# First layer of a four-layer gated stack: the coarse cosine by an absolute value, GpSimd's totals first, the scaling a round later

### What does this kernel compute?

```python
scores = jnp.einsum('bthd,bghd->bhtg', Q, K) / np.sqrt(DH)
topv, topi = jax.lax.top_k(scores, K_TOP)          # K_TOP = 32, 4 heads, 154 keys
probs = jax.nn.softmax(topv, axis=-1)
...
attn_mean = attn.mean(axis=1)
c_t = jnp.einsum('btg,bgd->btd', attn_mean, V)
...
def s4d(x, log_dt, A_re, A_im, C_re, C_im, D_skip):
    dtA = dt[:, None] * A
    dC = C * (jnp.exp(dtA) - 1.0) / A
    powers = jnp.exp(dtA[:, :, None] * jnp.arange(L))
    K = 2.0 * jnp.einsum('dn,dnl->dl', dC, powers).real
    ...
y = s4d(x, ...)
y = y * (1.0 + mod_gate * scale_out) + mod_gate * shift_out
```

### Which lines change?

Before, VectorE reduced the coarse phase twice, once with an offset of a quarter turn for the cosine. After it, only the sine's phase is reduced; ScalarE takes its absolute value and makes the cosine as a sine of a quarter turn less that. The signal to ScalarE moves from round 2 to round 1. In `leave`, GpSimd subtracts the totals ahead of the exponentials, each with its own waits. VectorE scales the inverse transform's result one round later.

```diff
                         act.wait_ge(state_dve, 3)
+                        nc.scalar.activation(ccos[:], csin[:], ACT.Abs).then_inc(abs_done, 1)
+                        act.wait_ge(abs_done, 1)
                         nc.scalar.activation(csin[:], csin[:], ACT.Sin, scale=-TWO_PI).then_inc(state_act, 1)
                         nc.scalar.activation(ccos[:], ccos[:], ACT.Sin, scale=-TWO_PI, bias=quarter_rad).then_inc(state_act, 1)
...
                     if g == 1:
                         dve.wait_ge(state_pool, 1)
-                        step(reduced(csin[:], coarse[:], cang[:], 0.0))
-                    if g == 2:
-                        reduced(ccos[:], coarse[:], cang[:], 0.25).then_inc(state_dve, 1)
+                        reduced(csin[:], coarse[:], cang[:], 0.0).then_inc(state_dve, 1)
...
-                    b = blocks_at(g, 16)
+                    b = blocks_at(g, 17)
                     if b is not None:
                         dve.wait_ge(y_ready, b + 1)
...
                 def leave(i):
                     pool.wait_ge(e_rest_done, i + 1)
+                    if i >= 2:
+                        pool.wait_ge(inverse_done, i - 1)
+                    pool.tensor_tensor(total[:, i % 2, :], t_all[:, i % 2, :], t_rest[:, i % 2, :], ALU.subtract).then_inc(total_done, 1)
                     if i:
                         pool.wait_ge(prob_done, i)
                     pool.tensor_tensor(left[:], e_all[:], e_rest[:], ALU.subtract).then_inc(left_done, 1)
-                    if i >= 2:
-                        pool.wait_ge(inverse_done, i - 1)
-                    pool.tensor_tensor(total[:, i % 2, :], t_all[:, i % 2, :], t_rest[:, i % 2, :], ALU.subtract).then_inc(total_done, 1)
```

More of the change, by code:

```diff
@@ L2237, in layer0_attention @@
                  "u_done", "yr_done", "z_done", "less1_done", "less2_done", "state_pool", "x_added", "den_ready", "gains_ready",
-                 "bias_scaled", "gain_scaled", "first_out", "c2_ready", "csin_scaled", "z_laid")
+                 "bias_scaled", "gain_scaled", "first_out", "c2_ready", "csin_scaled", "z_laid", "abs_done")
         (qk_in, vf_in, bias_in, masks_in, params_in, tables_in, ff_in, bias_laid, k_out, kern_in,
@@ L2247, in layer0_attention @@
          u_done, yr_done, z_done, less1_done, less2_done, state_pool, x_added, den_ready, gains_ready,
-         bias_scaled, gain_scaled, first_out, c2_ready, csin_scaled, z_laid) = (sem(n) for n in names)
+         bias_scaled, gain_scaled, first_out, c2_ready, csin_scaled, z_laid, abs_done) = (sem(n) for n in names)
         off_part, off_part_rad, quarter_rad, sign = (consts[:, n:n + 1] for n in range(4))
```

### What does the profiler show before the change?

The page is one execution under the profiler, slowest core; times in us unless marked ns, Lnnn a source line. Parts: engine busy times, 40 slices in busy tenths (PEclk is TensorE's granted clock), DMA queues, the critical chain, the costliest instruction groups (busy, mean ns, idle before and its releaser), DMA issues. The chain is left out here.

```text
span 1873.8 us, 27774 instructions
## 1 busy us (share of the span) xinstructions
PE 1671.6 (89%) x9298; PEld 1278.4 (68%) x9298; DVE 1238.5 (66%) x3492; ACT 841.6 (45%) x2015; POOL 327.2 (17%) x323
## 2 busy tenths in 40 slices
PE   5287884689799998899989999998999999989998
PEld 2175562467666665899976666665899999956564
DVE  6978765467466634378757667665788888855553
ACT  3755553355454443466644333223433333355443
POOL 4676560220100000044442000000000000010000
PEclk8588997699999998999999999998999999999999
DMA  3000000000588993000137537631000100021121
GB/s 110 1 13 1 1 1 17 1 30 1 132 157 154 158 150 89 6 1 2 49 119 152 135 74 144 109 88 41 24 2 1 24 1 2 1 91 40 41 40 40
DMA packets 58294, 104.91 MB, mean 56 GB/s; under 512 B 9375, under 2 KB 13447, under 8 KB 58152
## 3 DMA queue, kind: packets, MB, share of 16 engines
q1 hardware_dynamic: 57048, 101.89, 24.9%
q10 hardware_dynamic: 1104, 1.24, 0.3%
HBM read 100.68 MB, written 2.42 MB: 55 GB/s over the span
## 5 line engine op out<-in xcount | busy, mean ns | idle before, releaser
L767 PE MATMUL L_ffn_ps_acc<-L_ffn_hidden,L_ffn_down 128*128 128x512 f32 x640 | 325.8, 593 | 0.8 <-DVE L_ffn_hidden L904 0.4
L1292 ACT ACTIVATE L_xattn_prob<-L_xattn_ps_s,L_xattn_less 128x154 f32<-128x154 f32 (+1 forms) x384 | 195.0, 517 | 272.4 <-DVE L_xattn_less L1331 272.2
L1258 PE MATMUL L_xattn_ps_o<-L_xattn_values,L_xattn_probT 128*128 128x128 f32 (+1 forms) x1920 | 245.8, 275 | 0.5 <-DVE x_tokens L1379 0.5
L1258 PEld LDWEIGHTS L_xattn_ps_o<-L_xattn_values,L_xattn_probT 128*128 128x128 f32 (+1 forms) x1920 | 229.4, 192 | 0.8 <-issue 0.7
L1331 DVE TENSOR_REDUCE L_xattn_less<-L_xattn_ps_s 128x1 f32<-128x616 f32 (+1 forms) x192 | 153.3, 799 | 89.1 <-PE L_xattn_ps_s L263 86.5
L261 PE MATMUL L_ffn_ps_h<-L_ffn_x_high,L_ffn_up_high 128*128 128x512 f32 x224 | 152.8, 682 | 5.4 <-POOL L_ffn_up_low L695 5.4
L888 DVE TENSOR_TENSOR L_ffn_gated<-L_ffn_middle,L_ffn_ps_h 128x512 f32<-128x512 f32 x132 | 90.6, 686 | 96.1 <-PE L_ffn_ps_h L263 56.2
L904 DVE TENSOR_TENSOR L_ffn_hidden<-L_ffn_middle,L_ffn_share 128x512 f32<-128x512 f32 x128 | 88.9, 709 | 97.4 <-ACT L_ffn_middle L837 79.7
L261 PE MATMUL L_ffn_ps_h<-L_ffn_x_high_odd,L_ffn_up_high 128*128 128x512 f32 x224 | 152.3, 680 | 0.0
L830 ACT ACTIVATE L_ffn_middle<-L_ffn_ps_h 128x512 f32<-128x512 f32 x132 | 77.8, 598 | 164.7 <-PE L_ffn_ps_h L263 162.7
L767 PEld LDWEIGHTS L_ffn_ps_acc<-L_ffn_hidden,L_ffn_down 128*128 128x128 f32 x640 | 118.2, 189 | 32.0 <-issue 4.9
(11 more groups left out here) (539 smaller groups left out, 3617.1 us busy)
## 6 DMA issues: line engine op xcount, KB each, us to landing
L_ffn_share<-L_ffn_shares SPq DMA_DIRECT2D x64, 512.0 KB, 11.4
L_ffn_share_rest<-L_ffn_shares SPq DMA_DIRECT2D x64, 512.0 KB, 17.2
L_ffn_share<-L_ffn_shares SPq DMA_DIRECT2D x32, 256.0 KB, 3.7
L_ffn_up<-L_ffn_ups SPq DMA_DIRECT2D x14, 512.0 KB, 5.7
L_ffn_down<-L_ffn_downs SPq DMA_DIRECT2D x6, 512.0 KB, 10.6
L_ffn_down<-L_ffn_downs SPq DMA_DIRECT2D x8, 256.0 KB, 5.3
l_cos<-dft_cos SPq DMA_DIRECT2D x1, 1024.0 KB, 5.4
l_sin<-dft_sin SPq DMA_DIRECT2D x1, 1024.0 KB, 7.4
```

Of the source, the lines that this page charges most:

```text
L767: pe.matmul(ps_acc[:], down(c), hidden[:, n % HIDDEN, :], start=(c == 0), stop=(c == N - 1 and kind != "gelu")).then_inc(hid_used, 1)
L1258: mm = pe.matmul(ps_o[:, 0:DIM], probT[0:rows, n % 2, c, :], values[0:rows, base + c, :], start=(G == 1 or u == 0) and c == 0, stop=(G == ...
L1292: ins = nc.scalar.activation(out, scores, ACT.Exp, bias=less[:, n % 2, g:g + 1], accum_out=total[:, n % 2, g:g + 1])
```

### How fast was the old version?

| | |
|---|---|
| median of 3 runs | 1873.73 us |
| the profiled execution: time, span | 1875.76 us, 1873.8 us |
| stretch 37 to 263 us (the 64 rounds) | 226.0 us |
| there VectorE (DVE) busy | 187.01 us |
| there GpSimd (POOL) busy | 156.87 us |
| there ScalarE (ACT) busy | 138.58 us |
| there TensorE (PE) busy, granted clock | 161.45 us, 0.82 of full |

### Faster or slower?

The kernel now needs 0.55% less time.

The changed kernel took 1863.35 us (median of 5 runs, 1862.66 to 1867.2) against 1874.42 us before, measured side by side: a ratio of 0.9945, 95% interval 0.993 to 0.996. Timed once more it gave 0.995 (0.9935 to 0.9965). The change is faster by about 10 us, inside the predicted range and 1 us from the predicted time. The profiled execution took 1867.2 us with a span of 1865.2 us, 3.9 us over the median; its times are read only against marks inside the first layer.

A forecast was written before the change was run, and what follows sets the result against it. The prediction took VectorE to set the pace in the first layer. Its terms, 4 + 2.5 + 2.7 = 9.2 us of gain, led to 1864.5 us, with 1857 to 1870.5 expected.

The forecast's parts named there:

- 4 for the cosine: First layer, VectorE: removing two 128x2048 operations frees 6.0 us; some 2 go back beside GpSimd, 4 remain.
- 2.5 for the totals: VectorE's three waits for totals: totals ahead of differences come 1.48 us sooner, up to 4.4 us; 2 to 3 remain.
- 2.7 for the scaling: VectorE's two waits for the inverse transform: scaling a round later hides up to 1.97 us each; 2.5 to 3 counted.
- gave 2 back: VectorE's fine phases would run beside GpSimd, at 1.94 us per 1,024 columns against 1.23 alone, losing some 2 us.
- ScalarE's part: ScalarE, first layer: takes an absolute value before its two sines while waiting for VectorE, still finishing about 2 us sooner.
- a place where a gain is lost: VectorE's first gain from earlier totals is eaten by the wait for the state kernel's transfer behind it.
- later waits for ScalarE would take part of the scaling's gain: VectorE's scaling a round later hides up to 3.9 us; later waits for ScalarE leave 2.5 to 3.
- The prediction's strongest way to the slower side: First layer: freed VectorE runs into ScalarE and TensorE chains; later scaling delays GpSimd's mask 2 us in two blocks: 1876 us.

### Why the time fell, and why the prediction's sum was right for the wrong terms

The forecast was 1864.5 us from 1873.73, a gain of 9.2 us made of 4 for the cosine, 2.5 for the totals and 2.7 for the scaling. The time measured was 1863.35 us, a gain of about 10. The total was right and the cosine's gain real, but the terms were not right: that the sum came within 1 us is luck in part.

**The main cause is the cosine.** The change took a second reduction of the coarse phases, two operations over 128x2048, out of VectorE's string of work in the first layer, where they filled 49.48 to 55.43 us. With the cosine changed and the other two parts as before, the kernel took 0.9968 of the time before (0.9958 to 0.9979), 6.0 us less. With the other two parts alone it took 1.0005 (0.9993 to 1.0016), no less. In all five profiles that have the new cosine, VectorE came to its first product with the coarse cosines, in round 8, 6.4 to 8.3 us sooner after the first round.

**The cosine's term was mis-sized, 4 us for about 6.** The prediction took the 6 us of the removed operations and gave 2 back, because the next operations, the fine phases, would run beside GpSimd's work at 1.94 us per 1,024 columns instead of 1.23. That loss did not come. The four fine phases of round 4 took 3.8 us before and in all five profiles, for GpSimd was waiting for ScalarE's exponentials during most of them. Those of round 5 had been lengthened already before the change, to 7.1 us, and took 5.0 to 6.4 us after it; in four of the five profiles up to 1.4 us of that came back at small operations just behind them. So the removed reduction was worth its full 6.1 us at round 8, and the shifted overlap gave 0.3 to 2.2 us more instead of taking 2. The lengthening itself is real. With GpSimd's additions moved out of these rounds in the kernel before, 1.86 and 2.17 us became 0.74 and 1.23, and VectorE came to round 8's product 3.1 us sooner. The step that failed was to charge the new overlap as a loss without taking off the overlap that the same operations already paid for. Its price was no rate either: the 3.88 us of the reduction that it was read from were 1.73 us until GpSimd's instruction under way had ended, and 2.15 us of work.

**ScalarE's part was right.** The prediction had ScalarE make the absolute value while it would have waited for VectorE, and still finish about 2 us sooner. The absolute value was 1.89 us, as long as a sine of the same size, and the two sines were done 19.4 us after the first round instead of 21.7. The Trainium skill, "ScalarE: Activation LUTs", in its section on table sets, says that cheap functions such as the absolute value are in every set; the trace agrees, for between the absolute value at 53.25 us and the two sines behind it no table was loaded.

**The totals and the scaling brought nothing when run alone.** Each did what was foreseen locally: totals 1.45 us sooner, and a round of VectorE's work in front of the scaling. Together, without the new cosine, they took 9.3 us from two waits of VectorE, and the waits for the state kernel's transfer, for TensorE's transposes and for ScalarE's deviations grew by 7.3 us; the layer's end moved by 0.6 us. The prediction named the transfer as a place where a gain is lost, and said that later waits for ScalarE would take part of the scaling's gain. It stopped there. The wait for the transposes was in the same list of waits with 1.9 us, and rose to 4.8; a fourth wait for the totals, 1.5 us, lay behind the window of that list. What these later waits end on had hardly moved: behind the transfer VectorE went on 85.8 us after the first round, 86.0 before, and behind the first transposes at 168.7 and 168.6. So a wait shortened upstream came back downstream. The prediction's strongest way to the slower side had VectorE run into ScalarE and TensorE in this manner and lose time besides; for these two parts alone the running in is what came, without the loss.

**A rival explanation fell.** In the changed kernel TensorE's transforms and scores of a later block ran at a granted clock of 0.50 to 0.55 and took 1.9 us instead of 1.0, just where the gains vanished. So it seemed that the clock had eaten them. Matmuls whose results nobody reads, put into TensorE's idle time there, kept the clock up, and the layer ended at 261.7 us from its first round, 2.0 us sooner. But with the same matmuls and neither totals nor scaling it ended at 260.2 us. From the inversion of the fifth tile's totals on, both kernels gained the same on the one before, 3.7 and 3.8 us. The clock costs time here whatever VectorE's waits are; it is no reason why those two parts gave nothing.

**What stays open.** 6.0 us for the cosine alone and nothing for the rest make 6, while the whole measured 10.3 us the first time and 9.4 the second. The intervals of both measurements overlap that of the cosine alone. Whether the totals and the scaling add something once the cosine is changed was not settled; with the unread matmuls in both kernels, the cosine alone came to 0.9945 of the time before (0.993 to 0.9961) and the whole change to 0.994 (0.9925 to 0.9956), which shows no gain clear of the noise. Chance can make such a gap: two kernels that both have the cosine alone, and are the same code up to the fifth tile's totals, were 4.9 and 7.9 us ahead of the kernel before at that mark, and three that have all of the change up to there 6.6 to 8.3. Nearly all of the 3.0 us come from TensorE's clock, which behind the same idle time of 1.9 us was 0.50 in one execution and 1.00 in the other. From the first layer's end to the last instruction, in code that no kernel changed, it was 1564.2 us before, and 1562.0 and 1558.8 us in the two profiles of the whole change. How often each kernel meets the slow stretch, one profile for each can't tell.

### What carries over to other kernels?

When work is taken out of the engine that sets the pace, work out anew what its next operations will overlap with, and take off what they were stretched by before: only the difference counts. Here the price of such an overlap was the rest of the instruction that was under way on the other engine, so look at what will be under way when the operation starts. A list of waits is no list of gains. Shorten one, and ask which later wait of the same engine ends on a chain that hasn't moved; here 9.3 us of wait were removed and 7.3 us came back in four other rows. And a sum that comes out right proves none of its terms: run the parts alone.

### What did the runs show of the hardware?

**VectorE beside GpSimd.** A fine phase with two inputs of 128x1024 took 1.22 to 1.23 us alone and up to 2.55 us beside GpSimd, one with one input 0.74 and up to 2.02; GpSimd's own addition of 128x512 took 1.27 us beside VectorE's searches and 3.32 us beside VectorE's 128x2048 reduction. In the eight profiles 24 of these two-input operations (fine phases and coarse reductions) start while a GpSimd instruction still has over 0.1 us to run. From that instruction's end on, each takes 1.08 us for 128x1024 or 2.14 to 2.15 us for 128x2048, whatever it took in all: 2.17 = 1.09 + 1.08 us, 2.55 = 1.47 + 1.08, 3.88 = 1.73 + 2.15, 4.03 = 1.88 + 2.15. So in these rows the price of the overlap is the rest of the other engine's instruction, as if the operation stood still until then, and not a rate per column. The Trainium skill, "GPSIMD Engine Reference", section 1, Specifications, says that GpSimd shares its SBUF interfaces with VectorE, with contention for VectorE's instructions that have two SBUF inputs or run in a two-port mode. The rows of the two-input operations agree; for the operation with one input the traces don't show the mode.

**TensorE's clock after short idle times.** In the changed kernel the granted clock was 1.00 from 162 to 170 us, and 0.50 from 175.5 to 178, behind an idle time of 3.25 us: those are the levels of 2.4 and 1.2 GHz. Three unread matmuls of 128x512 in that gap, 2.74 us of work, kept the transforms behind it at 1.16 and 1.06 us instead of 2.07 and 1.92. Behind an idle time of 1.9 us the same transforms ran at 0.50 in one execution (2.08 us) and at 1.00 in another (1.16 us), with the same code up to there. In the kernel with the cosine alone the unread matmuls shortened the first layer, counted from the fifth tile's totals, by 4.4 us, and in the whole change by 3.3 to 3.7 us, in one or two profiles each; this had not been looked for when the change was predicted. In the time of the whole kernel it isn't clear of the noise: 0.9968 (0.9958 to 0.9979) became 0.9945 (0.993 to 0.9961).
